# Key scores, pooled products and matrix build between input and products of a two-sequence layer

## The diff under test

Four things change, all in phase b. The product of the pooled rows with Wq or Wk (`project`) is made with the weights as the stationary operand, 64 products of 16 columns, so that its result has features on partitions; a mask (`own_s`, loaded once) and one reduction pick each feature's own head. The key scores (`key_scores`, `key_turn`) are made with the weights of the heads stationary in column groups and 512 rows moving; ScalarE writes the result as bf16, VectorE the remainder as bf16, and TensorE turns and adds both with the selection matrix. The matrix build starts its first four pieces and the bias row chunk by chunk as the scaled chunks of Wt come. ScalarE takes one half of the copy of the pooled rows, two small VectorE operations become one, and the last wait of the build moves into the first product of phase c.

```diff
-    pxt_s = sbt("pxt_s", [128, NCH, 32], BF16)
-    wkt_s = sbt("wkt_s", [128, NCH, H], BF16)
-    wgk_s = sbt("wgk_s", [65, H], BF16)
+    pxt_s = sbt("pxt_s", [128, NCH, H], BF16)
+    own_s = sbt("own_s", [128, NCH, H], BF16)
+    wkt_s = sbt("wkt_s", [128, NCH, 32], BF16)
+    wgk_s = sbt("wgk_s", [65, 32], BF16)
...
+    hl_s = hbuf_s[:, 0:D].bitcast(BF16).rearrange("p (t v n) -> p t v n", v=2, n=TT)
...
             wmat = m_s if side else r1_s
+            for j in range(NCH):
+                for c in range(NCH):
+                    mm = e.matmul(pb[2][:, j * H:(j + 1) * H], wmat[:, c, blk(j)], pxt_s[:, c, :],
+                                  start=(c == 0), stop=(c == NCH - 1))
+            mm.then_inc(S["p_pw"], 1)
+
+        def key_scores(si, t):
+            if t >= 4:
+                e.wait_ge(S["v_lo"], NT * si + t - 3)
+            bank = pb[t % 4]
             for i in range(2):
+                for j in range(4):
+                    mm = e.matmul(bank[32 * j:32 * j + 32, :], wkt_s[:, 4 * i + j, :],
+                                  xT_s[:, t, 4 * i + j, :], start=(i == 0),
+                                  stop=(i == 1 and j > 0))
+            mm = e.matmul(bank[0:32, :], wgk_s[:], gte_s[0:65, t * TT:(t + 1) * TT],
+                          start=False, stop=True)
+            mm.then_inc(S["p_ks"], 1)
+
+        def key_turn(si, t):
+            e.wait_ge(S["v_lo"], NT * si + t + 1)
+            for b in range(4):
+                nb = 4 * t + b
                 for v in range(2):
-                    for j in range(4):
-                        mm = e.matmul(pb[2 + v][32 * j:32 * j + 32, :], pxt_s[:, 4 * i + j, :],
-                                      wmat[:, 4 * i + j, half(v)], start=(i == 0), stop=(i == 1))
-            mm.then_inc(S["p_pw"], 1)
-            e.wait_ge(S["v_mk"], 2 * n + 2)
-            for c in range(NCH):
-                mm = e.matmul(pb[7][:, c:c + 1], px_s[:, blk(c)], onesf_s[:, 0:1],
-                              start=True, stop=True)
-            mm.then_inc(S["p_sel"], 1)
+                    mm = e.matmul(pb[7][:, nb * H:(nb + 1) * H], hl_s[:, t % 2, v, blk(b)],
+                                  selb_s[:], start=(v == 0), stop=(v == 1))
+            mm.then_inc(S["p_kt"], 1)
 
         def phase_b(si):
             e.wait_ge(S["s_rr"], NT * (si + 1))
@@ -527,53 +550,58 @@
             e.wait_ge(S["v_pxt"], 3 * si + 2)
             e.wait_ge(S["v_ck"], si + 1)
             for c in range(NCH):
-                mm = e.matmul(pb[4][0:65, 0:H], wxt_s[:, c, :], wkt_s[:, c, :],
+                mm = e.matmul(pb[4][0:65, 0:H], wxt_s[:, c, :], wkt_s[:, c, 0:H],
                               start=(c == 0), stop=(c == NCH - 1))
             mm.then_inc(S["p_wgk"], 1)
-            e.wait_ge(S["v_px"], 2 * (3 * si + 2))
             e.wait_ge(S["v_wgk"], si + 1)
-            for b in range(NB):
-                for c in range(NCH):
-                    e.matmul(pb[0][:, b * H:(b + 1) * H], xT_s[:, b // 4, c, blk(b % 4)],
-                             wkt_s[:, c, :], start=(c == 0), stop=False)
-                mm = e.matmul(pb[0][:, b * H:(b + 1) * H], gte_s[0:65, blk(b)], wgk_s[:],
-                              start=False, stop=True)
-            mm.then_inc(S["p_ks"], 1)
+            for t in range(NT + 1):
+                if t < NT:
+                    key_scores(si, t)
+                if t > 0:
+                    key_turn(si, t - 1)
             pooled(si, 1)
             spread(3 * si + 2)
             project(si, 1)
 
-            e.wait_ge(S["v_T"], 2 * NCH * (si + 1))
             e.wait_ge(S["ld_wqc"], 16 * (si + 1))
             e.wait_ge(S["v_p"], 2 * si + 2)
-            for c in range(NCH):
+            for g in range(3):
+                cs = cgrp(g)
+                e.matmul(pb[4 + g][96:97, 0:cs.stop - cs.start], oneb_s[96:97, 0:1],
+                         wx_s[96:97, cs], start=True, stop=False)
+
+            for j in range(NCH):
+                e.wait_ge(S["v_T"], 2 * NCH * si + 2 * (j + 1))
+                for u in range(4):
+                    c, cs = u // 3, cgrp(u % 3)
+                    mm = e.matmul(pb[u][:, 0:cs.stop - cs.start], r2_s[:, j, blk(c)],
+                                  r1_s[:, j, cs], start=(j == 0), stop=(j == NCH - 1))
+                    if j == NCH - 1:
+                        mm.then_inc(S["p_m"], 1)
                 for g in range(3):
-                    u = 3 * c + g
-                    if u >= 4:
-                        if u % 2 == 0:
-                            e.wait_ge(S["s_me"], 12 * si + u // 2 - 1)
-                        else:
-                            e.wait_ge(S["v_me"], 12 * si + u // 2 - 1)
                     cs = cgrp(g)
-                    for j in range(NCH):
-                        mm = e.matmul(pb[u % 4][:, 0:cs.stop - cs.start], r2_s[:, j, blk(c)],
-                                      r1_s[:, j, cs], start=(j == 0), stop=(j == NCH - 1))
-                    mm.then_inc(S["p_m"], 1)
+                    mm = e.matmul(pb[4 + g][96:97, 0:cs.stop - cs.start], colb_s[:, 0, j:j + 1],
+                                  r1_s[:, j, cs], start=False, stop=(j == NCH - 1))
+            mm.then_inc(S["p_row"], 1)
+            for u in range(4, 3 * NCH):
+                c, cs = u // 3, cgrp(u % 3)
+                if u % 2 == 0:
+                    e.wait_ge(S["s_me"], 12 * si + u // 2 - 1)
+                else:
+                    e.wait_ge(S["v_me"], 12 * si + u // 2 - 1)
+                for j in range(NCH):
+                    mm = e.matmul(pb[u % 4][:, 0:cs.stop - cs.start], r2_s[:, j, blk(c)],
+                                  r1_s[:, j, cs], start=(j == 0), stop=(j == NCH - 1))
+                mm.then_inc(S["p_m"], 1)
             e.wait_ge(S["s_me"], 12 * (si + 1))
             e.wait_ge(S["v_me"], 12 * (si + 1))
+            e.wait_ge(S["s_mg"], 3 * (si + 1))
             for g in range(3):
                 cs = cgrp(g)
-                nw = cs.stop - cs.start
                 for c in range(NCH):
-                    e.matmul(pb[g][0:65, 0:nw], wxt_s[:, c, :], m_s[:, c, cs],
-                             start=(c == 0), stop=(c == NCH - 1))
-                for c in range(NCH):
-                    e.matmul(pb[g][96:97, 0:nw], colb_s[:, 0, c:c + 1], r1_s[:, c, cs],
-                             start=(c == 0), stop=False)
-                e.matmul(pb[g][96:97, 0:nw], oneb_s[96:97, 0:1], wx_s[96:97, cs],
-                         start=False, stop=True).then_inc(S["p_mg"], 1)
-            e.wait_ge(S["v_mg"], 3 * (si + 1))
-            e.wait_ge(S["s_mg"], 3 * (si + 1))
+                    mm = e.matmul(pb[5 + g][0:65, 0:cs.stop - cs.start], wxt_s[:, c, :],
+                                  m_s[:, c, cs], start=(c == 0), stop=(c == NCH - 1))
+                mm.then_inc(S["p_mg"], 1)
...
                         e.matmul(ext, xT_s[:, k, c, blk(b)], m_s[:, c, D:ME],
                                  start=(c == 0), stop=False)
+                if k == 0 and b == 0:
+                    e.wait_ge(S["v_mg"], 3 * (si + 1))
...
         def centre(m, banks, scale):
-            for v in range(2):
-                e.tensor_scalar(out=px_s[:, half(v)], in0=pb[banks + v][:], scalar1=scale,
-                                scalar2=0.0, op0=ALU.mult, op1=ALU.add,
-                                accum_out=sm_s[:, 4 + v:5 + v]).then_inc(S["v_px"], 1)
-            e.wait_ge(S["v_px"], 2 * m + 2)
-            e.tensor_add(sm_s[:, 6:7], sm_s[:, 4:5], sm_s[:, 5:6]).then_inc(S["v_ms"], 1)
-            e.wait_ge(S["v_ms"], m + 1)
-            e.tensor_scalar(out=sm_s[:, 7:8], in0=sm_s[:, 6:7], scalar1=-1.0 / D, scalar2=None,
-                            op0=ALU.mult).then_inc(S["v_nm"], 1)
+            e.tensor_scalar(out=px_s[:, half(1)], in0=pb[banks + 1][:], scalar1=scale,
+                            scalar2=0.0, op0=ALU.mult, op1=ALU.add,
+                            accum_out=sm_s[:, 5:6]).then_inc(S["v_px"], 1)
+            e.wait_ge(S["v_px"], m + 1)
+            e.wait_ge(S["s_px"], m + 1)
+            e.tensor_scalar(out=sm_s[:, 7:8], in0=sm_s[:, 4:5], scalar1=sm_s[:, 5:6],
+                            scalar2=-1.0 / D, op0=ALU.add, op1=ALU.mult).then_inc(S["v_nm"], 1)
             e.wait_ge(S["v_nm"], m + 1)
             e.tensor_scalar(out=pxc_s, in0=px_s, scalar1=sm_s[:, 7:8], scalar2=None,
                             op0=ALU.add).then_inc(S["v_pxc"], 1)
...
             own_heads(si, 0)
-            e.tensor_add(p_s[:, 0, :], pb[7][:, 0:NCH], cols_s[:, 0, :]).then_inc(S["v_p"], 1)
+            e.tensor_add(p_s[:, 0, :], sm_s[:, 8:16], cols_s[:, 0, :]).then_inc(S["v_p"], 1)
...
-            e.wait_ge(S["p_ks"], si + 1)
+            e.tensor_copy(out=wgk_s[:, 0:H], in_=pb[4][0:65, 0:H]).then_inc(S["v_wgk"], 1)
             for t in range(NT):
-                e.tensor_tensor(out=xs_s[:, blocks(t), 2:NS],
```

(123 more changed lines are left out.)

## The computation

```python
x = x + 0.5 * ffn(layernorm(x))
x = x + attn(layernorm(x))
x = x + 0.5 * ffn(layernorm(x))

def attn(x):                      # 4096 rows, 1024 features, 16 heads of 64
    q = x @ Wq + bq
    k = x @ Wk + bk
    q_w = softmax((q @ Wqa + bqa) / 8, axis=rows)        # rows x heads
    pooled_q = einsum('sh,shd->hd', q_w, q)              # 1024 numbers
    qk = k * pooled_q
    k_w = softmax((qk @ Wka + bka) / 8, axis=rows)
    pooled_k = einsum('sh,shd->hd', k_w, qk)             # 1024 numbers
    return (pooled_k * q) @ Wt + bt + q
```

## Baseline

| | |
|---|---|
| time, median of 3 runs | 988.13 us (986.61 to 989.24) |
| the profiled execution, its own time | 987.93 us |
| span of its slowest core | 986.4 us |
| spans of the 8 cores | 976.1 to 986.4 us |
| TensorE (PE) busy | 728.0 us, 74% of the span |
| VectorE (DVE) busy | 541.6 us, 55% |
| ScalarE (ACT) busy | 370.3 us, 38% |
| phase b of the first sequence | about 209.5 to 325.1 us |
| phase b of the second sequence | about 660.6 to 782.0 us |
| granted TensorE clock, 234 to 253 us | 0.50 |
| granted TensorE clock, 283 to 315 us | 0.93 |

### Profiler output for the unedited kernel

The page is one execution under the profiler, slowest core; times in us unless marked ns, Lnnn a source line. Parts: engine busy times, 40 slices in busy tenths (PEclk is TensorE's granted clock), DMA queues, the critical chain, the costliest instruction groups (busy, mean ns, idle before and its releaser), DMA issues.

```text
span 986.4 us, 16616 instructions; the slowest of 8 cores (976.1 to 986.4 us)
## 1 busy us (share of the span) xinstructions
PE 728.0 (74%) x5262; PEld 364.4 (37%) x5262; DVE 541.6 (55%) x1471; ACT 370.3 (38%) x739; POOL 29.9 (3%) x41
## 2 busy tenths in 40 slices
PE   1367787545469989999975777645449999999995
PEld 1344354114234444444432333213324444444441
DVE  3556766642332356666674778753241246666666
ACT  1747875520001233333335878450001123333332
POOL 1100000000000000000000100000000000000000
PEclk9978677555669999999985765655559999999995
DMA  8999402806200506999999890002500001222224
GB/s 219 136 202 170 75 1 27 134 13 121 51 1 1 86 23 116 179 180 177 177 189 218 129 155 1 1 0 35 137 1 1 1 1 65 98 96 86 86 86 171
DMA packets 37449, 89.91 MB, mean 91 GB/s; under 512 B 3506, under 2 KB 11954, under 8 KB 36724
## 3 DMA queue, kind: packets, MB, share of 16 engines
q0 software_dynamic: 25632, 44.34, 31.3%
q1 hardware_dynamic: 11732, 44.50, 12.5%
HBM read 97.51 MB, written 35.65 MB: 135 GB/s over the span
## 4 chain that ended last, share of the span: by engine, by line
PE 61%; DVE 18%; issue 9%; ACT 7%; DMA 4%; DVEq 1%; ACTq 0%; POOL 0%; POOLq 0%; SPq 0%
PE pb L594 23%; PE pb L373 8%; PE pb L559 6%; DVE xN_s L848 6%; ACT junk_s L1110 3%; PE pb L610 3%; PE pb L601 3%; PE pb L447 3%; DMA wxt_s<-woutT_l 3%; PE pb L479 2%; DVE hbuf_s L755 2%; DVE r_s L1059 2%; PE pb L597 2%; PE pb L537 1%; PE pb L504 1%
## 5 line engine op out<-in xcount | busy, mean ns | idle before, releaser
L594 PE MATMUL pb<-m_s,xT_s 128*128 128x512 bf16 x1024 | 256.2, 378 | 1.2 <-DVE mg_s L995 1.2
L1110 ACT ACTIVATE junk_s<-xN_s 128x1024 bf16<-128x1024 bf16 x192 | 202.7, 1055 | 130.7 <-DVE xN_s L1005 93.3
L1005 DVE SCALAR_TENSOR_TENSOR xN_s<-pb,stat_r,xN_s 128x512 bf16<-128x512 f32 x128 | 96.0, 750 | 140.9 <-PE pb L601 140.9
L594 PEld LDWEIGHTS pb<-m_s,xT_s 128*128 128x128 bf16 x1024 | 95.5, 97 | 120.1 <-issue 11.5
L373 PE MATMUL pb<-hbuf_s,w2d_s 128*128 128x256 bf16 x512 | 111.9, 308 | 33.1 <-DVE hbuf_s L755 33.0
L755 DVE TENSOR_SCALAR hbuf_s<-sT_s,inner_s,nb_s 128x256 bf16<-128x256 bf16 x448 | 119.1, 343 | 7.7 <-ACT sT_s L1126 7.7
L597 PE MATMUL pb<-m_s,xT_s 128*128 128x66 bf16 x512 | 99.0, 193 | 0.0
L848 DVE TENSOR_TENSOR xN_s<-pb,xN_s 128x512 bf16<-128x512 f32 x128 | 83.2, 687 | 12.9 <-PE pb L447 10.0
L1059 DVE TENSOR_TENSOR r_s<-pb,xN_s 128x512 f32<-128x512 f32 x128 | 81.6, 682 | 9.9 <-PE pb L610 6.8
L373 PEld LDWEIGHTS pb<-hbuf_s,w2d_s 128*128 128x128 bf16 x512 | 49.9, 99 | 97.1 <-issue 90.9
L447 PE MATMUL pb<-wx_s,gte_s 65*128 65x512 bf16 x128 | 63.9, 522 | 27.6 <-DVE xN_s L848 26.9
(11 more groups left out here) (186 smaller groups left out, 697.3 us busy)
## 6 DMA issues: line engine op xcount, KB each, us to landing
out<-r_s SPq DMA_DIRECT2D x64, 512.0 KB, 3.3
xN_s<-xN POOLq DMA_DIRECT2D x16, 1024.0 KB, 22.6
xT_s<-xT POOLq DMA_DIRECT2D x8, 1024.0 KB, 17.0
r_s<-wqT_l SPq DMA_DIRECT2D x1, 4096.0 KB, 18.5
r_s<-wkT_l POOLq DMA_DIRECT2D x2, 2048.0 KB, 29.1
r_s<-wq_l POOLq DMA_DIRECT2D x2, 2048.0 KB, 17.8
m_s<-wk_l POOLq DMA_DIRECT2D x2, 2048.0 KB, 17.3
r_s<-wt_l POOLq DMA_DIRECT2D x2, 2048.0 KB, 23.5
```

Source lines behind the costliest of these rows:

```text
L594: e.matmul(out[:], xT_s[:, k, c, blk(b)], m_s[:, c, half(v)], start=(c == 0), stop=False)
L1005: e.scalar_tensor_tensor(out=xN_s[:, nb, half(v)], in0=pb[pair + v][:], scalar=stats["r1"][:, nb:nb + 1], in1=xN_s[:, nb, half(v)], op0=AL ...
L1110: e.activation(out=junk_s[:], in_=xN_s[:, nb, :], func=AF.Square, bias=0.0, scale=1.0, accum_out=stats[key][:, nb:nb + 1]).then_inc(S["s_s ...
```

## Timing with the edit

| | before | after |
|---|---|---|
| time, median of 4 runs each on one chip | 988.68 us (986.61 to 989.32) | 963.69 us (962.99 to 965.35) |
| the profiled execution, its own time | 987.93 us | 963.62 us |
| span of its slowest core | 986.4 us | 962.1 us |

What follows compares the result with a forecast made beforehand. Phase b was taken as a serial chain, so cuts come off the end, once per sequence: gains 7.2, 2.7, 4.7 and 0.6 us, loss 1.7, sum 13.5 us, 27 in all, giving 961 us, range 951 to 971.

Steps and rivals of the forecast that it cites:

- The product: Product with Wq or Wk in phase b: 64 narrow products replace 16 wide and 16 full-precision ones, gain 3.6 us, twice: 7.2 us.
- its bound of 43 ns each: Price of a narrow product, from 288 old key-score products in 12.4 us; 64 take at most 2.8 us, estimated 2.3.
- The build: Matrix build in phase b: TensorE can start after the first scaled chunk, about 1.5 us in, gain 4.7 us a sequence.
- the last wait: The wait before phase c: the change saves about 0.6 us a sequence.
- The copy: Copy of pooled rows in phase b: ScalarE on one half, one small operation less, gain about 0.9 us, three times: 2.7 us.
- The key scores: Key scores in phase b: 14.0 us after against 12.4 us before, a loss of 1.7 us a sequence.
- The step that failed: Key scores: three wide steps of about 0.30 us a tile; ScalarE and VectorE in series make about 1.43 us a tile.
- The low estimate of the key loss: Key scores: the loss was put at 1.7 us a sequence.
- The fear that column-group products might not run side by side: Key scores: 9 wide products a tile at 0.43 us would take 31 us, 996 us in all; slower had chance 0.03.

## Afterwards

### Why the prediction was right, and where a term was wrong

**Main cause, measured.** The kernel went from 988.7 to 963.7 us because the product of the pooled rows with Wq and Wk got short. It runs four times in a serial chain. With this product alone put back as before, the kernel took 0.992 of the time of the kernel before measured beside it (981.8 of 989.9 us) instead of 0.975: 16.9 us more, two thirds of the gain. What went is mainly the sum over partitions by 16 full-precision TensorE products of 3.56 us in all; with the weights stationary the result has features on partitions, and a mask and a reduction on VectorE of 0.30 us each do the same.

**The product: right.** The forecast was a gain of 3.6 us each time from narrow products of at most 43 ns. The 64 took 1.81 us (28 ns each), the stage 3.0 to 3.2 us instead of 6.6 to 7.1: 3.8 us less each time, or 7.7 us a sequence against 7.2 forecast. The forecast had priced the products at 2.3 us: its bound of 43 ns each came from the old key scores and held a stop of TensorE in it (below).

**The build: right.** The forecast was 4.7 us a sequence from starting TensorE after the first scaled chunk and 0.6 us from the last wait. From the scaling to the first product of the next phase it took 48.3 us before and 42.8 us after, 5.5 us. Put back alone, the old build cost 9.7 us for two sequences.

**The copy: right in kind, too large.** The forecast was 0.9 us each of three times. In the chain of the slowest core the way from the start of the copy to the centring, the subtraction of the mean, fell from 2.06 to 1.25 us, 0.8 us; averaged over the 8 cores the two pooling stages with their copies fell by 0.3 to 0.8 us each, since the pooling itself varies. Put back alone the old copy cost 2.7 us by the times, less than their uncertainty of 3.5 us; phase b was 5.3 us longer for the two sequences in that kernel.

**The key scores: the right sign, the term mis-sized.** The forecast was a loss of 1.7 us a sequence, 14.0 us after. The stage takes 16.5 us on every core, and the loss is 4.1 us in the first sequence and 2.2 in the second. The step that failed put a wide step at 0.30 us, the mean over the old query pooling, and let the hand-over through ScalarE and VectorE set the tile's 1.43 us. But in that pooling the clock had risen on the way. Two windows of the kernel before, core 0 (window, its length, busy us and instructions of TensorE products, weight loads, VectorE, ScalarE, GpSimd, then granted clock, DMA share, GB/s):

```profile
216.60:219.00 2.40, 2.40 (x31) 1.04 (x24) 0.17 (x1) 0.00 (x0) 0.00 (x0) 0.50 0.00 0
219.00:221.40 2.40, 2.36 (x44) 1.10 (x36) 0.00 (x0) 0.00 (x0) 0.00 (x0) 0.98 0.00 0
```

Its steps of four products started 0.42 us apart up to 219.0 us and 0.22 us apart behind it. In the new key scores the granted clock stays at 0.50 throughout, the wide step is 0.43 us, and TensorE's own 1.71 us a tile is longer than the hand-over, which shows only at the ends. With the two loads that run beside it moved away the stage took the same 16.5 us, so the loads do not make it slow.

**What the prediction did not see.** It took the old key scores' 12.4 us as 43 ns for each product. They take 27 ns each (7.8 us in all); the rest was a stop of TensorE of 3 us and 1.6 us of other steps. The loads beside them, of Wt and of the kept matrix, cause the stop: with the old key scores in the changed kernel and these loads moved behind them, the stage took 9.3 us on all cores; with the loads beside them, 16.6 us in the first sequence and 12.9 us in the second. The changed kernel with the old key scores and the loads in place took 958.9 us (0.969 of the kernel before, against 0.975), 5.7 us less than with the new ones, of which the stages show 3.5 us. So the rewriting of the key scores is a loss carried by the other parts. With the loads moved as well it took 953.0 us beside 986.4 us of the kernel before, one run each, the shortest time measured.

**The sum.** For a sequence, from stages: product 7.7, build 5.5, copy about 1.8 (with a third copy read from one core's chain), key scores -3.2, 11.8 us in all against 13.5 forecast. Twice that is 23.6 us, and phase b as a whole shows 23.9. The low estimate of the key loss makes most of the difference to the forecast 27. The parts put back one at a time add to 16.9 + 9.7 + 2.7 - 5.7 = 23.6 us against the 25 measured. Each is uncertain by 3 to 4 us, so this excludes only large effects of one part on another, and one such effect is seen: the old key scores took 12.4 us in the first sequence of the kernel before and 16.6 us in the changed one, with two stops in place of one.

The fear that column-group products might not run side by side did not come true: eight of them took 0.97 us a tile, two steps of about 0.43 us and not eight.

### What to carry to other kernels

In a serial chain choose the operand that stays in TensorE so that the result lies as its next reader wants it; the sum over partitions by full-precision products of one column (3.56 us) cost more here than the product itself (1.61 us). Take the price of a product from a stretch at the clock that the new code will have, not from an average over a rise. Before a stage is rewritten because it is long, look in its chain for stops that no engine causes, and at what the DMA engines do in them: here the stage of old key scores was 9.3 us of work and 3 to 7 us of such stops, and the shortest kernel measured kept the old form and had two loads moved.

### What the runs showed of the hardware

- A dense row of narrow products next to heavy loads stops at fixed places of the program. With the old key scores in the changed kernel TensorE stopped in the first sequence for 2.9 to 4.2 us after product 148 of the stage, and again 128 products and 128 weight loads later, on all 8 cores; each stop of core 0 held one packet of the instruction queue of 0.02 MB. In the kernel before, the stop came after product 179 in the first sequence and after product 155 in the second, again the same on all cores. By these counts the instructions ahead of the stage decide where its stops fall and how many there are, which was not tried by itself. The Trainium skill, "Runtime: NRT & Kernel Launch", Instruction fetch mechanics, gives blocks of 256 instructions and says that crossing from one to the next is mostly hidden; the spacing of 256 agrees, but the stops were not hidden here where loads filled the DMA engines. Where the loads were moved away, two such packets fell into the stage of 9.3 us and no stop of that length. The new key scores, 136 products in 16 us beside the same loads, showed no such stop.
- The granted clock stayed at 0.50 during the key scores of either form: 16 us of column-group products with TensorE 84 to 86% busy, and 8.7 us of narrow ones with it 90% busy (7.83 of 8.70 us). In the build, with products of up to 512 columns, the clock rose behind the first two chunks: the four pieces of a chunk took 1.49 us at first and 0.79 us from the third chunk on. The granted clock of the slowest core was 0.50 from 272.30 to 276.26 us, the first two chunks, and 0.99 from 276.26 to 285.03 us, the other six.
